# Feed-forward steps, VectorE's and GpSimd's work in another order, and key tiles in natural order, in an 8-core transformer layer

### What is the reference?

```python
q_amp = _split_heads(softplus(x @ Wq_amp.T));  k_amp = ...            # likewise
q_phi = _split_heads(math.pi * tanh(x @ Wq_phi.T));  k_phi = ...
q_amp = q_amp / sqrt(mean(q_amp * q_amp, axis=-1, keepdims=True) + eps)   # k_amp likewise
scores = (q_amp cos(q_phi) . k_amp cos(k_phi) + q_amp sin(q_phi) . k_amp sin(k_phi)) / sqrt(HEAD_DIM)
scores = scores * exp(score_log_scale)[None, :, None, None]
attn = softmax(where(tril, scores, -inf), axis=-1)
x = layernorm(x + (attn @ v) @ Wo.T)
h = butterfly(x @ W_exp + b_exp, up_weights)           # 9 stages over 512 features
h = butterfly(gelu(h + up_bias), down_weights)
x = layernorm(x + h @ W_con + b_con + down_bias)
```

### What was edited?

Key tiles go through attention in natural order. The feed-forward steps move: the up steps to slots 7 to 13 (from 19 to 22), `up_turn` and the two down steps are cut in halves, each with its own copy out, at 24 to 31 (from 28, 34 and 37), the turn of tile 0 to 34. GpSimd makes the factors of the up matrix wholly before those of the down matrix, all squares first. VectorE takes the softplus work in another order, all normalising of units 2 to 4 ahead of their turns, and the up copies between the splits. TensorE makes the mean squares of units 2 to 4 and all values ahead of `spread` 1, and has fewer warming matmuls in the tail. ScalarE's logarithms and the reading of the flag move.

```diff
-KT_ORDER = (0, 1, 2, 3, 4, 5, 6, 7, 8, 14, 9, 15, 10, 13, 12, 11)
+KT_ORDER = tuple(range(16))
-SPREAD_AT = ((("spread", 2), 0), (("spread", 3), 1), (("spread", 4), 7))
-
-STEPS = ((("up_lo", 0), 19), (("up_lo", 1), 20), (("up_mid", 0), 21), (("up_mid", 1), 22), (("up_turn",), 28), (("o_turn", 0), 32),
-         (("down_mid",), 34), (("attn_turn", 0), 35), (("wo", 0), 36), (("down_lo",), 37), (("x1_turn", 0), 40))
+STEPS = ((("spread", 2), 0), (("spread", 3), 1), (("spread", 4), 5), (("up_lo", 0), 7), (("up_lo", 1), 8), (("up_mid", 0), 12), (("up_mid", 1), 13),
+         (("up_turn", 0), 24), (("up_turn", 1), 25), (("down_mid", 0), 27), (("down_mid", 1), 28), (("down_lo", 0), 30), (("down_lo", 1), 31), (("o_turn", 0), 34),
+         (("attn_turn", 0), 35), (("wo", 0), 36), (("x1_turn", 0), 39))
...
-            return (ps_m[:, 0, :], ps_m[:, 1, :], ps_o[:, 0, :], ps_s[:, 3, :], ps_o[:, 1, :])[u]
+            return (ps_m[:, 0, :], ps_m[:, 1, :], ps_o[:, 0, :], ps_s[:, 0, :], ps_o[:, 1, :])[u]
...
                 if k == "down_mid":
-                    pe.wait_ge(mid_ready, 1)
+                    pe.wait_ge(mid_ready, 2)
                     pe.wait_ge(down_hi_done, 2)
...
                 elif k == "up_turn":
                     pe.wait_ge(up_hi_done, 2)
                     m = fill(s)
-                    for b in range(HB):
-                        ins = by_strips(m[:, b * P:(b + 1) * P], up_feat[:, b, 0:D], ident[:, :])
+                    for i in (0, 1):
+                        ins = by_strips(m[:, i * P:(i + 1) * P], up_feat[:, 2 * s[1] + i, 0:D], ident[:, :])
...
             if sl.n == 0:
                 pe.wait_ge(edge_ready, 1)
-                pe.wait_ge(msq_log, 1)
+                pe.wait_ge(tanh_done, 4)
...
                 step(("y", 0))
-                keep_warm(ps_o[:, 0, :], 10)
+                keep_warm(ps_o[:, 0, :], 5)
+                pe.matmul(y_bank(1)[:, 0:D], bias_ones[:, :], out_bias_sb[:, :], start=True, stop=False)
                 step(("x1_turn", 1))
-                keep_warm(ps_o[:, 0, :], 5)
+                keep_warm(ps_o[:, 0, :], 4)
...
             phases(4)
-            pe.wait_ge(flag_ready, 1)
-            flag = pe.value_load(shifted[0:1, 0:1])
+            for u in range(2, NU):
+                mean_squares(u)
             pe.wait_ge(v_w_loaded, 16)
             make_values(3)
             pe.wait_ge(tanh_done, 1)
             make_values(0)
             make_values(4)
-            pe.wait_ge(tanh_done, 4)
-            for u in range(2, NU):
-                mean_squares(u)
+            pe.wait_ge(tanh_done, 2)
             make_values(1)
+            pe.wait_ge(tanh_done, 3)
+            make_values(2)
             pe.wait_ge(tanh_done, 5)
             spread(spread_bank(1), 1).then_inc(spread_made, 1)
-            make_values(2)
+            pe.wait_ge(flag_ready, 1)
+            flag = pe.value_load(shifted[0:1, 0:1])
...
             soft_log(0)
+            soft_exp(2)
             soft_log(1)
-            soft_exp(2)
+            soft_exp(3)
             soft_log(2)
-            soft_exp(3)
             soft_exp(4)
+            soft_log(3)
+            rms_of(0)
+            soft_log(4)
...
+            square(2)
...
-            square(2)
+            square(3)
+            square(4)
...
-            for i in range(LO):
-                for d in (0, 1):
+            for d in (0, 1):
+                for i in range(LO):
                     lo_stage(d, i)
-            for d in (0, 1):
                 widen(widen_lo, lo_ready, d)
-            for i in range(MID):
-                for d in (0, 1):
+                for i in range(MID):
                     mid_stage(d, i)
-            for d in (0, 1):
                 widen(widen_mid, mid_ready, d)
...
+            def take_up(s):
+                free(s, dve.tensor_copy(up_feat[:, 2 * s[1]:2 * s[1] + 2, :], full(s)[:, 0:2 * (D + 1)].rearrange("p (b f) -> p b f", b=2)))
+
             def take_down(s):
-                free(s, dve.tensor_copy(down_feat[:, :, :], full(s).rearrange("p (b f) -> p b f", b=HB)))
+                free(s, dve.tensor_copy(down_feat[:, 2 * s[1]:2 * s[1] + 2, :], full(s)[:, 0:2 * D].rearrange("p (b f) -> p b f", b=2)))
+
+            def take_turn(i):
+                free(("up_turn", i), dve.tensor_copy(up_w[:, 2 * i * P:2 * (i + 1) * P], full(("up_turn", i))[:, 0:2 * P]))
...
             values(3)
+            for u in (0, 4, 1):
+                values(u)
             normalise(1)
-            values(4)
-            for u in range(3):
-                values(u)
-            for u in range(1, NU):
-                if u > 1:
-                    normalise(u)
-                half_angle(u)
-                turn(u)
-                split(u)
+            values(2)
+            half_angle(1)
+            turn(1)
+            split(1)
+            for u in (2, 3, 4):
+                normalise(u)
+            half_angle(2)
+            turn(2)
+            split(2)
+            for i in (0, 1):
+                take_up(("up_lo", i))
+            half_angle(3)
+            turn(3)
+            split(3)
+            for i in (0, 1):
+                take_up(("up_mid", i))
+            half_angle(4)
+            turn(4)
+            split(4)
+            dve.wait_ge(coef_loaded, 16 * 3)
+            for bit in (0, 1):
+                hi_stage(0, up_feat[:, :, :], bit, up_hi_done)
...
-            for k in ("up_lo", "up_mid"):
-                for i in (0, 1):
-                    free((k, i), dve.tensor_copy(up_feat[:, 2 * i:2 * i + 2, :], full((k, i))[:, 0:2 * (D + 1)].rearrange("p (b f) -> p b f", b=2)))
-            for bit in (0, 1):
-                hi_stage(0, up_feat[:, :, :], bit, up_hi_done)
-            free(("up_turn",), dve.tensor_copy(up_w[:, :], full(("up_turn",))))
+            for i in (0, 1):
+                take_turn(i)
...
             for bit in (1, 0):
                 hi_stage(1, down_feat[:, :, :], bit, down_hi_done)
+            for i in (0, 1):
+                take_down(("down_mid", i))
+            for i in (0, 1):
+                take_down(("down_lo", i))
             take_sums(0, 1)
             attend(0)
-            take_down(("down_lo",))
```

More of the change, by code:

```diff
@@ L115, in layer @@
     tile_ends = [max(sl.n for sl in slots if sl.kt < (t + 1) * P // EDGE) for t in range(QT)]
-    spreads = [("spread", u) for u in range(2, NU)]
     end_order = [("o_turn", 1), ("attn_turn", 1), ("wo", 1), ("y", 0), ("x1_turn", 1)]
-    misc_order = spreads + [s for s, n in STEPS] + end_order
+    misc_order = [s for s, n in STEPS] + end_order
+    early = [s for s, n in STEPS if s[0] in ("spread", "up_lo", "up_mid")]
     misc = {s: (i % 2, i // 2) for i, s in enumerate(misc_order)}
     after = {n: [] for n in range(last + LAG + 1)}
-    place_at = dict(SPREAD_AT)
-    place_at.update(STEPS)
+    place_at = dict(STEPS)
     at = 0
@@ L155, in layer @@
         rms_eps = sb("rms_eps", [P, 1])
+        minus_half = sb("minus_half", [P, 1])
         mask_keys = sb("mask_keys", [P, P], BF16)
@@ L205, in layer @@
         lnv = sb("lnv", [P, QT])
-        minus_half = sb("minus_half", [P, 1])
         max_in = soft[:, 0:S // 2 + 1]
@@ L228, in layer @@
         scale_max = sem("scale_max")
-        scales_split, q_scale_exp, scales_ready, flag_ready = (sem(n) for n in ("scales_split", "q_scale_exp", "scales_ready", "flag_ready"))
+        scales_split, scales_exp, scales_ready, flag_ready = (sem(n) for n in ("scales_split", "scales_exp", "scales_ready", "flag_ready"))
         amp_made, amp_bounded, amp_exp, amp_log, amp_sum, squared = (sem(n) for n in ("amp_made", "amp_bounded", "amp_exp", "amp_log", "amp_sum", "squared"))
         squared_late = sem("squared_late")
-        msq_made, msq_log, rms_done, spread_made = sem("msq_made"), sem("msq_log"), sem("rms_done"), sem("spread_made")
+        msq_made, msq_log, rms_done, spread_made = (sem(n) for n in ("msq_made", "msq_log", "rms_done", "spread_made"))
         phi_made, tanh_done, half_done, trig_done, normed = (sem(n) for n in ("phi_made", "tanh_done", "half_done", "trig_done", "normed"))
@@ L428, in step @@
                     if k == "down_mid":
-                        pe.wait_ge(mid_ready, 1)
+                        pe.wait_ge(mid_ready, 2)
                         pe.wait_ge(down_hi_done, 2)
                     else:
-                        taken(("down_mid",))
+                        pe.wait_ge(lo_ready, 2)
+                        taken(("down_mid", s[1]))
                     m = fill(s)
                     wide = mid_wide if k == "down_mid" else lo_wide
-                    for b in range(HB):
-                        ins = by_strips(m[:, b * D:(b + 1) * D], wide[:, 1, b, :], down_feat[:, b, :])
+                    for i in (0, 1):
+                        b = 2 * s[1] + i
+                        ins = by_strips(m[:, i * D:(i + 1) * D], wide[:, 1, b, :], down_feat[:, b, :])
                     full(s, ins)
@@ L470, in step @@
```

(69 more changed lines are left out.)

### What does the profiler show before the change?

How to read it: one execution, slowest core, us unless ns; L and a number is a source line. 1 busy time by engine, 2 the same in 40 slices (tenths; PEclk the granted TensorE clock), 3 DMA queues, 4 the chain that set the end, 5 groups by cost and what they waited for, 6 DMA issues and landing times.

```text
span 105.2 us, 4164 instructions; the slowest of 8 cores (100.0 to 105.2 us)
## 1 busy us (share of the span) xinstructions
PE 82.7 (79%) x1621; PEld 57.5 (55%) x1621; DVE 60.0 (57%) x126; ACT 56.7 (54%) x85; POOL 41.7 (40%) x90
## 2 busy tenths in 40 slices
PE   2799773953999999899989999907999777899700
PEld 2365223642997666565555565506678546577500
DVE  5673955999169999999113793881223312333220
ACT  0414458999933698599945794900526392211300
POOL 4993058988779988879400000000000100020220
PEclk9999999999589999999999999985589999999975
DMA  1989506004430174746441000000000000000101
GB/s 13 235 196 247 181 10 220 7 3 106 102 104 0 22 202 106 207 123 167 118 106 27 6 6 0 6 0 6 0 0 6 6 3 6 0 6 0 33 11 31
DMA packets 7229, 6.91 MB, mean 66 GB/s; under 512 B 1314, under 2 KB 6308, under 8 KB 7204
## 3 DMA queue, kind: packets, MB, share of 16 engines
q1 hardware_dynamic: 6628, 6.32, 22.8%
q10 hardware_dynamic: 576, 0.27, 1.2%
HBM read 2.91 MB, written 0.13 MB: 29 GB/s over the span
## 4 chain that ended last, share of the span: by engine, by line
PE 47%; DVE 17%; issue 12%; DMA 7%; ACT 7%; SPq 3%; POOL 1%; POOLq 1%; DVEq 1%; ACTq 0%
PE ps_o L530 13%; PE ps_m L369 10%; PE ps_s L504 7%; DMA w_sb<-w_in 4%; PE ps_s L362 4%; DMA kq_words<-parts 4%; DVE hi_a L947 3%; DVE hi_b L947 3%; SPq L330 2%; ACT phase L656 2%; PE ps_m L398 2%; ACT phase L662 2%; PE ps_o L394 2%; DVE v_ext L931 2%; PE ps_o L388 1%
## 5 line engine op out<-in xcount | busy, mean ns | idle before, releaser
L687 ACT ACTIVATE prob<-ps_s 128x960 f32<-128x960 f32 (+11 forms) x42 | 34.4, 863 | 21.8 <-PE ps_s L509 21.5
L530 PE MATMUL ps_o<-prob,v_ext 128*9 128x128 f32 (+7 forms) x768 | 24.7, 248 | 1.2 <-issue 1.2
L836 POOL TENSOR_TENSOR rstd<-lnv,minus_half 128x1 f32<-128x1 f32 x4 | 2.2, 554 | 47.8 <-DVE lnv L986 47.8
L504 PE MATMUL ps_s<-kq_words 64*128 64x256 f16 (+15 forms) x256 | 15.3, 227 | 0.8 <-DMA kq_words<-parts 0.6
L530 PEld LDWEIGHTS ps_o<-prob,v_ext 128*9 128x9 f32 x768 | 12.9, 91 | 5.0 <-issue 1.3
L504 PEld LDWEIGHTS ps_s<-kq_words 64*128 64x128 f16 x256 | 6.8, 96 | 9.5 <-issue 9.2
L509 PE MATMUL ps_s<-one_hot,mask_keys 64*128 64x32 bf16 (+5 forms) x84 | 8.0, 186 | 0.7 <-issue 0.7
L362 PE MATMUL ps_s<-xT_sb,w_sb 128*128 128x512 f32 (+1 forms) x12 | 6.8, 700 | 0.7 <-DMA w_sb<-w_in 0.7
L699 ACT ACTIVATE hidT<-ps_s,up_bias_sb 128x128 f32<-128x128 f32 x8 | 2.3, 368 | 8.4 <-PE ps_s L581 4.6
L369 PE MATMUL ps_m<-ident,o_sb 128*32 128x128 f32 x64 | 3.0, 346 | 4.1 <-DVE o_sb L995 4.1
L1066 DVE COPY up_feat<-ps_m 128x258 f32<-128x258 f32 x4 | 1.7, 427 | 6.7 <-PE ps_m L369 6.7
(11 more groups left out here) (150 smaller groups left out, 167.2 us busy)
## 6 DMA issues: line engine op xcount, KB each, us to landing
kq_words<-parts SPq DMA_DIRECT2D x18, 128.0 KB, 2.5
xT_sb<-xT SPq DMA_DIRECT2D x4, 256.0 KB, 6.3
kq_words<-first_parts SPq DMA_DIRECT2D x6, 128.0 KB, 2.7
lo_sb<-lo_coef SPq DMA_DIRECT2D x1, 512.0 KB, 7.5
kq_words<-parts SPq DMA_DIRECT2D x6, 64.0 KB, 2.8
up_feat<-up_x SPq DMA_DIRECT2D x1, 258.0 KB, 3.2
w_sb<-w_in ACTq DMA_DIRECT2D x2, 128.0 KB, 4.9
down_feat<-down_x SPq DMA_DIRECT2D x1, 256.0 KB, 2.8
```

The lines of the kernel that those rows point to most:

```text
L504: pe.matmul(ps_s[:, 2 * s + b, i * w:(i + 1) * w], kq[rows, sl.first + i, keys], kq[rows, sl.first + i, EDGE * kt:NQ], start=(i == 0), sto ...
L530: ins = pe.matmul(ps_o[32 * j:32 * j + VW, t, blk * P + lo - t * P:(blk + 1) * P], v_ext[:, sl.kt, h, :], prob[:, sl.n % NPROB, h % 2, col ...
L687: ins = act.activation(prob[:, sl.n % NPROB, :, 0:n], ps_s[:, 2 * s:2 * s + 2, 0:n], ACT.Exp, scale=DOWN)
```

### How fast was the old version?

| | |
|---|---|
| time, median of 3 runs | 106.1 us (105.92 to 106.45) |
| profiled execution: its time, span of the slowest core | 106.77 us, 105.2 us |
| spans of the 8 cores | 100.0 to 105.2 us |
| PE (TensorE matmul) busy | 82.7 us, 79% |
| DVE (VectorE) busy | 60.0 us, 57% |
| ACT (ScalarE) busy | 56.7 us, 54% |
| POOL (GpSimd) busy | 41.7 us, 40% |
| chain that ended last | PE 47%, DVE 17%, issue 12%, DMA 7%, ACT 7% |

### What was predicted before the run?

TensorE, issuing in order, was taken to be stopped by VectorE. 3.4 us gained around the down steps, 0.7 us in the tail and some 0.3 us from short last slots sum to 4.4 us: 101.7 us, range 98.9 to 104.9.

### Faster or slower?

New time over old: 1.021, so slower.

The changed kernel took 108.12 us (median of 4 runs, 107.75 to 108.46) against 106.01 us for the kernel before, a ratio of 1.021 (95% interval 1.013 to 1.029): slower by 1.3 to 2.9%, where 101.7 us was forecast. Some executions are a few per cent longer than the rest, many of them with the cores of one die at a lower granted clock; medians here are of all executions, ratios and mean spans (the spans of the eight cores averaged) of the others alone.

The account below looks back on a forecast made before the run.

Parts of the forecast that it names:

- Slot 0 2.5 us sooner: End of the setup: mean squares, all values and spread 1 leave the path behind the last tanh, slot 0 some 2.5 us sooner.
- let spread 1 go ahead of the last tanh: Setup on TensorE: spread 1, 1.77 us in series behind the last tanh, was to run ahead of it.
- VectorE's 6.7 us of idling mostly goes: VectorE idled 6.7 us for four feed-forward copies at slots 19 to 22; up steps at 7 to 13 mostly remove this.
- its chain: VectorE: spread 4 awaited until 38, units 2 to 4 with copies until 52, up stages until 56.5, down stages until 63.7 us.
- The down stages end at 63.7 us: End of VectorE's butterfly chain, forecast at 63.7 us instead of 70.55 us.
- Stops of TensorE of 1.7 us ahead of `up_turn` and about 3 us ahead of `down_mid`: TensorE meets up_turn at slot 24 and down_mid at slot 27 too early, stopping 1.7 and about 3 us.
- the clock falls again behind it: TensorE's clock falls again in the likely case, so the 2.5 us estimated lost between 71.5 and 77 us stay lost.
- The tail gives 0.7 us: Tail of the kernel: fewer warming matmuls and an earlier bias product give 0.7 us.
- starved TensorE in the last slots: Last slots, part of the slower case: natural order of the key tiles leaves TensorE without work.
- The strongest way to the other side: Both stops lower the clock, 2.5 us each, copies lengthen the second by 2 us, last slots starve: 106.8 us; slower 0.10.

### Why was the prediction wrong?

The forecast was 101.7 us from 106.1, and the changed kernel took 108.1 us. The main cause of the measured outcome is one edit in the setup on TensorE: the mean squares of unit 0 now stand ahead of the amplitudes of units 2 to 4. Made alone in the kernel before, it took that kernel from 106.02 to 108.02 us (ratio 1.021, 1.010 to 1.031), as much as the whole change did; put back alone in the changed kernel, on another chip, it took 2.5 us off the mean span of the cores (105.2 to 102.7 us). That only removes the slowdown. The forecast gain stayed away for two further reasons: a flag read with a jump on VectorE that the new order exposes, and down steps placed so early that TensorE stops for them and runs at the low clock behind it. With all three undone the kernel took 100.83 us.

- **Slot 0 2.5 us sooner: wrong, and the step that turned the sign.** The prediction looked only at the end of the setup. It put the new place of the mean squares of unit 0 at nothing. The mean square waits for VectorE's square of unit 0, which VectorE reaches behind the bounding of unit 1, so on unit 1's data too; TensorE works in order and holds the amplitudes of units 2 to 4 back, those hold ScalarE's exponentials, and these the last tanh and slot 0. In the slowest core the amplitudes of units 2 and 3 began at 13.74 instead of 9.93 us (some 0.9 us of it since x arrived later in that core) and took 3.74 instead of 1.88 us; over all cores they began at 11.6 to 13.7 instead of 8.6 to 10.9 us. Slot 0 began at 35.9 instead of 32.8 us there, and at 33.2 instead of 31.4 us in the median core.
- **The rest of the 2.5 us did not come even with that edit undone.** The prediction let spread 1 go ahead of the last tanh; that was a misreading, as `spread(spread_bank(1), 1)` stands behind `pe.wait_ge(tanh_done, 5)` in both kernels. The mean squares and values did leave the path, but TensorE then stands 2.04 us for the tanh, and the twenty warming matmuls behind the stop took 3.68 us in one core where they had taken 2.35 us. Slot 0 started at 30.0 to 32.1 us in four cores, about where it was before (30.1 to 32.8 us).
- **VectorE's 6.7 us of idling mostly goes: wrong for its first part.** In the kernel before VectorE stands 3.73 us behind its last split, until TensorE's first up step is done:

```profile
53.21 0.65 PE L369 MATMUL ps_m<-up_feat,lo_wide 128*32 128x129 f32 x16
53.99 0.43 DVE L1066 COPY up_feat<-ps_m 128x258 f32<-128x258 f32 x1 [3.73 <-PE ps_m L369]
```

  It also reads a flag and jumps over the row maxima in that time. The changed kernel moves this read behind the up stages, where only the short `up_turn` could hide it. The chain of waits has it, in the slowest core:

```profile
61.11 0.71 DVE up_feat L943
...
61.97 0.55 DVEq L1073
...
62.55 0.07 DVEq L1074
62.62 2.80 issue
...
65.56 0.43 DVE up_w L998
```

  L1073 is the read, L1074 the branch, and 2.80 us of issue follow it. Without read and branch (left out together) the gap is gone and the mean span 1.3 us shorter, on another chip. The other new wait on VectorE, 3.6 us for TensorE's spread of unit 4, the prediction had in its chain; normalising that unit later removed it and left the median at 108.18 us. The Trainium skill, "Runtime: NRT & Kernel Launch", section "Instruction fetch mechanics", says that a taken branch out of the window of loaded instructions waits for a fetch. The trace agrees in kind, with 2.80 us of issue behind the jump; that a fetch fills them no run here shows. The Trainium skill, "Advanced Engine Details and Errata", section "Control Flow Timing", has about 108 ns for a compare-and-branch. The branch's own row has 0.07 us; with what follows it, the jump took 2.87 us, and the measurement decides.
- **The down stages end at 63.7 us: 71.6 us measured.** Of the 7.9 us, 5.6 are the late slot 0 (35.9 us where 30.3 was reckoned) and 2.3 the chain from slot 0 to there. Within it only the turn between the up and the down stages was mis-sized, at 5.2 us where 2.5 was reckoned, and that is where the read lies. The other links were about right: units 2 to 4 with the copies 13.8 us for 14, the up stages 4.6 for 4.6, the down stages 4.6 for 4.7.
- **Stops of TensorE of 1.7 us ahead of `up_turn` and about 3 us ahead of `down_mid`: the first about right (1.5 us in the slowest core, 0.8 to 2.5 in all), the second mis-sized.** It measured 6.3 us in the slowest core, 5.0 to 6.6 in all. Without the read it was 4.2 us in the slowest core; with the down steps at slots 30 to 33 instead of 27 to 31 it was 3.1 us; with both, and the mean squares put back, 1.5 us. That the clock falls again behind it was right: granted 0.58 from 72 to 76 us, that is mostly the lower of its levels of 1.2 and 2.4 GHz, behind 6.3 us in which TensorE did nothing. Only with the stop down to 0.6 to 1.5 us did the clock stay at 1.00 in all cores, so the loss behind the stop, which the prediction put at 2.5 us and wrote off, can be avoided.
- **The tail gives 0.7 us: 1.9 us measured**, from the last sums of tile 1 to the end, 17.1 to 15.2 us. Which of the shorter warming, the earlier bias product and the faster stretch of y gave how much wasn't tried, nor was the order of the key tiles. That it starved TensorE in the last slots, as the prediction feared, did not come: TensorE was busy for 13.4 of the 14 us from 76 to 90 us.
- **The gain of the reordering is real but needs those three out of the way.** The changed kernel with the mean squares put back, without VectorE's flag read (and so without the way for large score scales), and with the down steps three slots or less later took 100.83 us against 106.02 us (ratio 0.955, 0.947 to 0.963). The strongest way to the other side that was named (stops that lower the clock, 106.8 us) saw the long stop and missed the setup, and the time lay above even that.

What stays open: how much of the 1.0 us by which the changed kernel's mean span is above that of the kernel before with the setup edit alone (105.2 against 104.2 us, on other chips) belongs to each of the read, the stops and the wait for spread 4 (its removal alone gave 0.7 us, within the scatter). The gains of 1.3 and 1.5 us for the read and for the places were measured on a chip where the changed kernel did not run, and the kernel before differs by 0.9 us between the chips (101.0 to 101.9 us), so their sizes are rough; that all three undone together turn the slowdown into a gain was measured against the kernel before on one chip. Whether two of the three would do was not tried.

### What carries over to other kernels?

Cost every line of a reordering that stands in an in-order engine's queue, those near the start first: a wait placed ahead of work that another engine's chain needs shifts everything, and no later slack took it back here. Before counting an engine's idle time as free to remove, ask what it does in that time besides waiting; here a flag read and a jump were hidden in it. Place a step that depends on a long chain behind the work that can run without it, and judge several such delays together: alone two of them gave about 1.3 and 1.5 us, and the low clock behind the stop stayed with each undone alone and went with all three.

### What did the runs show of the hardware?

VectorE's jump over a long block that isn't run had 2.80 us of issue behind it, after a read of 0.55 us, and VectorE stood for 3.7 to 4.1 us there in all eight cores; without read and jump the gap was gone. TensorE's granted clock was 0.50 from 71.5 to 76 us even behind a stop of 3.1 us, and it fell in all eight cores behind stops of 2.2 to 6.6 us ahead of `down_mid` in five kernels; behind stops of 0.6 to 1.5 us at that place it stayed at 1.00 in all eight. Cores of one execution start slot 0 up to 4.4 us apart (31.5 to 35.9 us in the changed kernel).
